# Self and cross attention: the next group's row normalisation begun three steps sooner and spread over more steps

## The chip, the cores and the metric

The kernel runs on one core of a Trainium2 chip. The metric is the time of one execution on the device, in microseconds (us). Engines are named as in the profile: PE is TensorE's matmuls, PEld its weight loads, DVE is VectorE, ACT is ScalarE, POOL is GpSimd, SP is SyncE (here it only starts DMAs). Each engine runs its own instructions strictly in program order and waits for the others by semaphores.

## The reference

The input x has 128 sequences of 64 tokens with 160 channels, 8192 tokens in all; the context has 256 channels. Four stages follow one another:

```python
# stage "ip": attention over a text context and 20 heads of 8, out @ Wo.T + bo + residual
x = _L0_xattn_ref(x, ctx_2048, ...)
# stages "self", "cross", "ff"; 20 heads of 64, INNER = 1280
n = _layer_norm(x, ln1_g, ln1_b)
x = x + _attention(n, n, a1_wq, a1_wk, a1_wv, a1_wo, a1_bo)
n = _layer_norm(x, ln2_g, ln2_b)
x = x + _attention(n, context, a2_wq, a2_wk, a2_wv, a2_wo, a2_bo)
x = _geglu_ff(_layer_norm(x, ln3_g, ln3_b), ff_w1, ff_b1, ff_w2, ff_b2) + x

def _layer_norm(x, g, b):
    m = jnp.mean(x, axis=-1, keepdims=True)
    v = jnp.mean(jnp.square(x - m), axis=-1, keepdims=True)
    return (x - m) * jax.lax.rsqrt(v + EPS) * g + b
```

The row normalisation of the title is `_layer_norm`. Everything is float32; projections are made of several matmuls of rounded parts ("hi", "lo", "rem").

## The kernel before, in words

The tokens are cut into 16 groups (`GROUPS`) of 512 tokens, each as 4 tiles of 128 rows (`TILES`). Each of the four stages runs over all 16 groups before the next one begins; between stages x lies in DRAM.

The self and cross stages share the function `attention`. For each group every engine runs a body of ten steps, s = 0 to 9 (`UNITS`), one step for each of ten units of softmax work. The work is pipelined by hand: in step s PE projects queries, keys and values of slice s, computes the scores of unit s-2, transposes the probabilities of unit s-4 and multiplies by the values for unit s-5 (`back(g, s, n)` names the unit n steps back, which in the first steps belongs to the group before). In step s DVE and POOL both treat unit s-2: DVE takes the maximum of the scores (L365), subtracts it (L373), and once ACT has made the exponential (L391) it sums it (L379) and inverts the sum (L387). POOL then multiplies by the inverse (`sm.normalise`, L407) into `sm_prob`; despite its name this is the softmax's division and not the row normalisation. In steps 4 and 5 the output projection of the group before is made on PE (`project_out`, L885) and added to x on DVE (L588).

The row normalisation of group g+1 is made inside the body of group g, a chain of six parts:

- `statistics` on DVE (L509, L512, L513), tile by tile, two tiles in step 5 and two in step 6;
- `inverse_root` on POOL (L520, L522), in step 6, after that step's L407;
- `normalise` of `Norm` on DVE (L531), two tiles in step 7 and two in step 8, into `ln_hat`;
- `affine` on POOL, in step 8, after that step's L407: `ln_hat` times the gain (L540), plus the shift into the first 128 columns of `ln_n` (L545), and plus the shift into the other 128 columns of `ln_n`, where the last 32 channels stand four times (L548, "the copies").

In step 0 of the next body PE computes the scores of the last body's unit 8 (L853), and then turns `ln_n` (`turn`, `Norm.transpose`, L557). Each of the two turns waits for both halves of `ln_n`: `pe.wait_ge(self.ready, 2 * g + 2)`. From there ACT rounds the result (`round_hi`, L563), DVE makes the remainders (`rest_lo`, L569 and L572), and only then can PE begin the first query projection of the group (L803). In the cross stage PE also turns the context in step 0 (L905), once before this group's `rest_lo` is needed and once after waiting for it.

SP loads x for the group after next once `ln_hat` of the next one is complete (`load`, L489). In group 0 from step 4 on, and in groups 1 and 15, ACT and DVE also split the next stage's weights, one piece per step (`Splitter`, L156, L164, L167).

In the ff stage and at the end of the ip stage the same parts are called at other places, which stay as they are.

Of the kernel before, what the change touches and what calls it, by code (L numbers as in the profile page):

```python
# [49 lines left out]
GROUPS = TOKENS // GROUP  # L50
# [13 lines left out]
def back(g, u, n):  # L64

    return (g, u - n) if u >= n else (g - 1, u - n + UNITS)


def real(g):

    return not (isinstance(g, int) and g < 0)


def over_groups(engine, body):

    body(0, True, False, True)
    body(1, True, True, True)
    with engine.Fori(2, GROUPS - 1) as g:
        body(g, True, True, True)
    body(GROUPS - 1, True, True, False)  # L80
    body(GROUPS, False, True, False)
# [341 lines left out]
class Norm:  # L423
# [100 lines left out]
    def normalise(self, dve, g, t):  # L524
        g = g + self.normed
        if t == 0:
            dve.wait_ge(self.root, g + 1)
            dve.wait_ge(self.var, TILES * (g + 1))
            if real(g - 1):
                dve.wait_ge(self.ready, 2 * g)  # L530
        dve.tensor_scalar(self.hat[:, t, :], self.x[:, t, :], self.mv[:, t, 0:1], self.rstd[:, t:t + 1],  # L531
                          ALU.subtract, ALU.mult).then_inc(self.hatted, 1)

    def affine(self, pool, g):

        which = (self.phase + (isinstance(g, int) and g == GROUPS)) % 2
        gain, shift = self.gains[which], self.shifts[which]
        g = g + self.normed
        pool.wait_ge(self.hatted, TILES * (g + 1))
        pool.tensor_tensor(self.hat[:], self.hat[:], gain[:].unsqueeze(1).broadcast_to([P, TILES, DIM]),  # L540
                           ALU.mult).then_inc(self.gained, 1)
        pool.wait_ge(self.gained, g + 1)
        if real(g - 1):
            pool.wait_ge(self.turned, 2 * g)
        pool.tensor_tensor(self.n[:, :, 0:P], self.hat[:, :, 0:P],  # L545
                           shift[:, 0:P].unsqueeze(1).broadcast_to([P, TILES, P]), ALU.add)\
            .then_inc(self.ready, 1)
        pool.tensor_tensor(self.n[:, :, P:2 * P].rearrange("p t (c r) -> p t c r", c=COPIES),  # L548
                           self.hat[:, :, P:DIM].unsqueeze(2).broadcast_to([P, TILES, COPIES, REM]),
                           shift[:, P:DIM].unsqueeze(1).unsqueeze(1).broadcast_to([P, TILES, COPIES, REM]),  # L550
                           ALU.add).then_inc(self.ready, 1)
# [39 lines left out]
def attention(nc, tag, loads, ln, weights, following, x_dram, ctx_dram, out_dram, identity, wo, bo, early):  # L591
# [6 lines left out]
    with ExitStack() as ctx:  # L598
# [49 lines left out]
        @block.sync  # L648
        def _(sp):
            def load_ctx(g):  # L650
                if real(g - 1):
                    sp.wait_ge(c_turned, 2 * g)
                sp.dma_start(c_x[:], ctx_in[g]).then_inc(c_arrived, 16)

            def body(g, front, tail, ahead):
                if isinstance(g, int) and g == 0:
                    if cross:
                        load_ctx(0)
                    loads.plain_loads(sp, plain)
                if ahead:  # L660
                    ln.load(sp, x_in, g + 1, g + 1)
                    if cross:
                        load_ctx(g + 1)
                if isinstance(g, int) and g == GROUPS - 1:
                    ln.load(sp, x_out, GROUPS, 0)
                if tail:
                    ln.store(sp, x_out, g - 1)
                if front:
                    ln.load_again(sp, x_in, g)

            over_groups(sp, body)

        @block.gpsimd
        def _(pool):
            pool.wait_ge(loads.loaded, loaded)

            def body(g, front, tail, ahead):
                for s in range(UNITS):
                    if front if s >= 2 else tail:
                        sm.normalise(pool, *back(g, s, 2))  # L680
                    if s == 2 and tail:
                        ln.residual(pool, g - 1)
                    if s == 6 and front:
                        ln.inverse_root(pool, g + 1)
                    if s == 8 and front:
                        ln.affine(pool, g + 1)

            over_groups(pool, body)

# [69 lines left out]
        @block.vector  # L759
        def _(dve):  # L760
            def body(g, front, tail, ahead):
                for s in range(UNITS):
                    splitter.at(g, s, lambda n: splitter.rest_lo(dve, n), behind=1)
                    if s in (4, 5) and tail:
                        ln.add(dve, sm.y, g - 1, 2 * (s - 4))
                    if front if s >= 2 else tail:
                        sm.maximum(dve, *back(g, s, 2))
                        sm.shift(dve, *back(g, s, 2))
                    if s == 0 and front:
                        for part in range(2):  # L770
                            ln.rest_lo(dve, sm.proj, g, part)
                    if s == 0 and front and cross:
                        for c in range(2):
                            dve.wait_ge(c_rounded, 2 * g + c + 1)
                            dve.tensor_tensor(c_lo[:, c, :], c_bank[c][:], c_hi[:, c, :].bitcast(F32),
                                              ALU.subtract).then_inc(c_split, 1)
                    if s in (4, 5) and tail:
                        ln.add(dve, sm.y, g - 1, 2 * (s - 4) + 1)
                    if front if s >= 2 else tail:
                        sm.add_up(dve, *back(g, s, 2))  # L780
                        sm.invert(dve, *back(g, s, 2))
                    if front and s in (5, 6):
                        for t in (2 * (s - 5), 2 * (s - 5) + 1):
                            ln.statistics(dve, g + 1, t)
                    if front and s in (7, 8):
                        for t in (2 * (s - 7), 2 * (s - 7) + 1):
                            ln.normalise(dve, g + 1, t)

            over_groups(dve, body)

        @block.tensor
# [788 lines left out]
```

## Time and profile before

| what | us |
|---|---|
| median of 3 runs (3123.0 to 3125.39) | 3123.85 |
| the profiled execution's own time | 3123.6 |
| its span, first to last instruction | 3121.8 |
| PE busy in the span | 2934.8 (94%) |
| DVE busy | 1783.5 (57%) |
| ACT busy | 1621.7 (52%) |
| POOL busy | 1177.7 (38%) |

The profile is that of one execution; 1.8 us of its time lie outside the span. Times in the rows are counted from the span's start. In a timeline's row the first number is the start, the second the duration (of all that the row merges, where it ends in x2 or more); in square brackets stands how long the engine had been idle before it, and who released it. The ip stage fills about the first 780 us, the self stage 780 to 1740, the cross stage 1740 to 2850, the ff stage the rest.

### The profile page before, as it was taken

The numbers are of one execution on the slowest core, as the hardware profiler recorded it, in microseconds if no ns is written. First come the engines' busy times: TensorE is split into PE (matmuls) and PEld (weight loads), VectorE is DVE, ScalarE is ACT, GpSimd is POOL, SyncE is SP. The second block draws the span as 40 slices with busy tenths as digits, with TensorE's granted clock in tenths as the row PEclk, the third lists the DMA queues.
The fourth block names the chain that finished last, engine by engine and source line by source line (L and its number), as shares of the span: only waits on it lengthen the run. The fifth ranks groups of instructions, "written<-read, shape, count | busy, mean of one in ns | idle before, by whom it ended". The sixth has DMA issues, their size and how long they took to land. (4 is left out here: it accounts for less than half of the span.)

```text
span 3121.8 us, 91720 instructions
## 1 busy us (share of the span) xinstructions
PE 2934.8 (94%) x37120; PEld 2372.8 (76%) x37120; DVE 1783.5 (57%) x3573; ACT 1621.7 (52%) x3022; POOL 1177.7 (38%) x839
## 2 busy tenths in 40 slices
PE   6789898986999999999999999999999999999999
PEld 4566666664787887888888778888888888887888
DVE  7988888888555445445446344444444444444554
ACT  4555555553655556556556455555555555553222
POOL 4576777775223223223223122222222222223433
PEclk9999999999999999999999999999999999999999
DMA  2111011101110000000001200000100000001221
GB/s 70 40 40 40 20 40 40 40 21 42 51 36 19 15 23 19 15 23 19 14 23 30 63 26 28 21 21 21 30 21 25 28 21 21 21 23 32 64 62 48
DMA packets 132899, 97.77 MB, mean 31 GB/s; under 512 B 5088, under 2 KB 132576, under 8 KB 132576
## 3 DMA queue, kind: packets, MB, share of 16 engines
q1 hardware_dynamic: 123936, 82.98, 9.4%
q10 hardware_dynamic: 8640, 9.70, 1.1%
q8 instruction: 297, 4.87, 0.7%
q14 instruction: 26, 0.21, 0.0%
HBM read 71.70 MB, written 20.97 MB: 30 GB/s over the span
## 5 line engine op out<-in xcount | busy, mean ns | idle before, releaser
L302 POOL TENSOR_TENSOR ip_sm_prob<-ip_sm_e,ip_sm_factor 128x1024 f32<-128x1024 f32 x160 | 414.6, 2591 | 224.7 <-DVE ip_sm_factor L262 205.9
L407 POOL TENSOR_TENSOR cross_sm_prob<-cross_sm_e,cross_sm_inverse 128x512 f32<-128x512 f32 x160 | 167.2, 1045 | 832.1 <-DVE cross_sm_inverse L387 825.2
L407 POOL TENSOR_TENSOR self_sm_prob<-self_sm_e,self_sm_inverse 128x512 f32<-128x512 f32 x160 | 167.3, 1046 | 670.0 <-DVE self_sm_inverse L387 670.0
L379 DVE TENSOR_REDUCE cross_sm_total<-cross_sm_e 128x8 f32<-128x512 f32 x160 | 109.3, 683 | 193.0 <-ACT cross_sm_e L391 193.0
L276 ACT ACTIVATE ip_sm_e<-ip_sm_e 128x512 f32<-128x512 f32 x160 | 101.1, 632 | 207.2 <-DVE ip_sm_e L245 206.5
L1166 DVE TENSOR_TENSOR ip_diagonal<-ip_keys,ip_mask 128x1024 f32<-128x1024 f32 x144 | 205.7, 1429 | 3.6 <-ACT ip_keys L1272 3.6
L315 PEld LDWEIGHTS ip_sm_turned<-identity_sb,ip_sm_prob 128*128 128x128 f32 x1280 | 141.0, 144 | 85.0 <-issue 74.4
L1436 PE MATMUL ip_sm_scores<-ip_diagonal,ip_queries 128*64 128x256 f32 x1280 | 185.7, 414 | 13.2 <-DVE ip_diagonal L1166 8.4
L315 PE MATMUL ip_sm_turned<-identity_sb,ip_sm_prob 128*128 128x128 f32 x1280 | 179.3, 284 | 19.6 <-ACT ip_sm_probT L283 16.5
L365 DVE TENSOR_REDUCE cross_sm_top<-cross_sm_scores 128x8 f32<-128x512 f32 x160 | 110.4, 690 | 148.1 <-PE cross_sm_scores L853 144.1
L885 PE MATMUL self_sm_y<-self_wo,self_outs 128*128 128x160 f32 x1280 | 186.6, 301 | 1.0 <-DVE ln_xo L588 1.0
L885 PEld LDWEIGHTS self_sm_y<-self_wo,self_outs 128*128 128x128 f32 x1280 | 182.4, 192 | 6.7 <-issue 1.4
L885 PE MATMUL cross_sm_y<-cross_wo,cross_outs 128*128 128x160 f32 x1280 | 184.5, 299 | 1.1 <-DVE ln_xo L588 1.0
L885 PEld LDWEIGHTS cross_sm_y<-cross_wo,cross_outs 128*128 128x128 f32 x1280 | 180.2, 190 | 7.0 <-issue 1.4
L379 DVE TENSOR_REDUCE self_sm_total<-self_sm_e 128x8 f32<-128x512 f32 x160 | 109.5, 684 | 128.7 <-ACT self_sm_e L391 128.6
L721 ACT ACTIVATE cross_outs<-cross_sm_out 128x512 f32<-128x512 f32 x160 | 95.8, 599 | 159.4 <-PE cross_sm_out L873 159.4
L721 ACT ACTIVATE self_outs<-self_sm_out 128x512 f32<-128x512 f32 x160 | 95.6, 597 | 158.4 <-PE self_sm_out L873 158.3
L704 ACT ACTIVATE cross_keys<-cross_sm_proj 128x512 f32<-128x512 f32 x160 | 95.6, 598 | 156.9 <-PE cross_sm_proj L821 156.9
L365 DVE TENSOR_REDUCE self_sm_top<-self_sm_scores 128x8 f32<-128x512 f32 x160 | 110.1, 688 | 101.6 <-PE self_sm_scores L853 94.3
L588 DVE TENSOR_TENSOR ln_xo<-cross_sm_y,ln_xr 128x160 f32<-128x160 f32 x64 | 20.8, 325 | 232.9 <-PE cross_sm_y L885 232.9
L1436 PEld LDWEIGHTS ip_sm_scores<-ip_diagonal,ip_queries 128*64 128x64 f32 x1280 | 84.2, 145 | 87.3 <-issue 59.9
L1025 ACT ACTIVATE ff_gate<-ff_gate_p,ff_b_sb 128x512 f32<-128x512 f32 x80 | 55.1, 689 | 174.9 <-PE ff_gate_p L1085 174.9
(194 smaller groups left out, 8000.0 us busy)
## 6 DMA issues: line engine op xcount, KB each, us to landing
x<-ln_xo SPq DMA_DIRECT2D x48, 320.0 KB, 2.5
ln_x<-x SPq DMA_DIRECT2D x48, 320.0 KB, 3.0
ln_xr<-x SPq DMA_DIRECT2D x48, 320.0 KB, 3.2
ip_c_x<-in_ctx SPq DMA_DIRECT2D x16, 512.0 KB, 4.8
cross_c_x<-in_ctx SPq DMA_DIRECT2D x16, 512.0 KB, 3.8
ip_x<-in_x SPq DMA_DIRECT2D x16, 320.0 KB, 4.2
ln_xr<-in_x SPq DMA_DIRECT2D x16, 320.0 KB, 3.5
out<-ln_xo SPq DMA_DIRECT2D x16, 320.0 KB, 2.4
```

The source lines that it names most:

```text
L276: act.activation(self.e[u % 2][:], self.e[u % 2][:], ACT.Exp, scale=scale).then_inc(self.exped, 1)
L302: pool.tensor_tensor(self.prob[r][:].rearrange("p k (b j) -> p k b j", b=2), self.e[r][:].unsqueeze(2).broadcast_to([P, BLOCKS, 2, 64]), s ...
L315: last = pe.transpose(self.turned[half][:, k * P:(k + 1) * P], self.prob[u % 2][:, 4 * half + k, :], identity[:])
L365: dve.tensor_reduce(self.top[:, u % 2, :, :], self.scored_keys(), axis=AX.X, op=ALU.max).then_inc(self.topped, 1)
L379: dve.tensor_reduce(self.total[:, u % 2, :, :], self.e[u % 2][:], axis=AX.X, op=ALU.add)\
L407: pool.tensor_tensor(self.prob[r][:], self.e[r][:], self.inverse[:, r, :, :].unsqueeze(3).broadcast_to([P, 2, 4, 64]), ALU.mult).then_inc( ...
L704: act.activation(keys[s % RING][:], sm.proj[(s + 1) % 2][:], ACT.Copy).then_inc(k_in, 1)
L721: act.activation(outs[:, u, :].rearrange("p (k b i) -> p k b i", k=4, b=2), sm.out[:, :, 0:256].rearrange("p b (k i) -> p k b i", k=4), AC ...
L885: last = pe.matmul(sm.y[:, 0:DIM], outs[:, 2 * w + z, block], wo_sb[:, u, :], start=u == 0, stop=u == UNITS - 1)
L1025: act.activation(gate[j % 2][:], psg[j % 2][:], ACT.Gelu, bias=b1_sb[:, FF_CHUNKS + j:FF_CHUNKS + j + 1]).then_inc(gelued, 1)
L1166: engine.tensor_tensor(diagonal[u % 2][:], seqs.unsqueeze(2).broadcast_to([P, 4, 4, 64]), mask_sb[:, q, :].unsqueeze(1).unsqueeze(3).broad ...
L1436: last = pe.matmul(sm.scores[u % 2][b * 64:(b + 1) * 64, i * 256:(i + 1) * 256], queries[:, q // 4, first:first + 64], diagonal[u % 2][:, ...
```

## The change

The parts are called sooner, and `affine` is cut into its three instructions, which are called in three steps. `affine` itself stays as a function of the three, for the ip and ff stages.

| part | engine | steps before | steps now |
|---|---|---|---|
| statistics | DVE | 5, 6 | 2, 3 |
| inverse root | POOL | 6 | 4 |
| normalise | DVE | 7, 8 | 5, 6 |
| times gain | POOL | 8 | 7 |
| plus shift, first half | POOL | 8 | 8 |
| plus shift, the copies | POOL | 8 | 9 |

```diff
+    def multiply_gain(self, pool, g):
+        gain, _ = self.vectors_of(g)
         g = g + self.normed
         pool.wait_ge(self.hatted, TILES * (g + 1))
         pool.tensor_tensor(self.hat[:], self.hat[:], gain[:].unsqueeze(1).broadcast_to([P, TILES, DIM]),
                            ALU.mult).then_inc(self.gained, 1)
+
+    def add_shift(self, pool, g):
...
         pool.wait_ge(self.gained, g + 1)
         if real(g - 1):
             pool.wait_ge(self.turned, 2 * g)
         pool.tensor_tensor(self.n[:, :, 0:P], self.hat[:, :, 0:P],
                            shift[:, 0:P].unsqueeze(1).broadcast_to([P, TILES, P]), ALU.add)\
             .then_inc(self.ready, 1)
+
+    def add_shift_copies(self, pool, g):
...
-                    if s == 6 and front:
+                    if s == 4 and front:
                         ln.inverse_root(pool, g + 1)
+                    if s == 7 and front:
+                        ln.multiply_gain(pool, g + 1)
                     if s == 8 and front:
-                        ln.affine(pool, g + 1)
+                        ln.add_shift(pool, g + 1)
+                    if s == 9 and front:
+                        ln.add_shift_copies(pool, g + 1)
...
+                    if front and s in (2, 3):
+                        for t in (2 * (s - 2), 2 * (s - 2) + 1):
+                            ln.statistics(dve, g + 1, t)
                     if front and s in (5, 6):
                         for t in (2 * (s - 5), 2 * (s - 5) + 1):
-                            ln.statistics(dve, g + 1, t)
-                    if front and s in (7, 8):
-                        for t in (2 * (s - 7), 2 * (s - 7) + 1):
                             ln.normalise(dve, g + 1, t)
```

On POOL, in the self stage's loop body, the stretch from step 7 to the end of step 9 reads before as follows; L407 is the softmax's division of steps 7, 8 and 9.

```order
L407 TENSOR_TENSOR self_sm_prob<-self_sm_e,self_sm_inverse 128x512
L404 REGISTER_ALU
L407 TENSOR_TENSOR self_sm_prob<-self_sm_e,self_sm_inverse 128x512
L540 TENSOR_TENSOR ln_hat<-ln_hat,ln_gain 128x640
L544 REGISTER_ALU
L545 TENSOR_TENSOR ln_n<-ln_hat,ln_shift 128x4x128
L548 TENSOR_TENSOR ln_n<-ln_hat,ln_shift 128x4x128
L404 REGISTER_ALU
L407 TENSOR_TENSOR self_sm_prob<-self_sm_e,self_sm_inverse 128x512
L78 REGISTER_ALU
L78 COMPARE_AND_BRANCH
```

The same stretch now (L540 has become L548, L545 has become L557, and the copies' L548 has become L563):

```order
L407 TENSOR_TENSOR self_sm_prob<-self_sm_e,self_sm_inverse 128x512
L548 TENSOR_TENSOR ln_hat<-ln_hat,ln_gain 128x640
L404 REGISTER_ALU
L407 TENSOR_TENSOR self_sm_prob<-self_sm_e,self_sm_inverse 128x512
L556 REGISTER_ALU
L557 TENSOR_TENSOR ln_n<-ln_hat,ln_shift 128x4x128
L404 REGISTER_ALU
L407 TENSOR_TENSOR self_sm_prob<-self_sm_e,self_sm_inverse 128x512
L563 TENSOR_TENSOR ln_n<-ln_hat,ln_shift 128x4x128
L78 REGISTER_ALU
L78 COMPARE_AND_BRANCH
```

The gain has moved ahead of step 8's division, and the copies have moved behind step 9's division, to the end of the body. Cross has the same order under its own names.

On DVE, in the self stage's first body, the end of step 8 and step 9 read before (L531 is the row normalisation of the last two tiles, L164 a piece of the weight splitting):

```order
L387 RECIPROCAL self_sm_inverse<-self_sm_total 128x8
L531 TENSOR_SCALAR ln_hat<-ln_x,ln_mv,ln_rstd 128x160 x2
L164 TENSOR_TENSOR cross_w_rem<-self_stage,cross_w_rem 32x320 x2
L365 TENSOR_REDUCE self_sm_top<-self_sm_scores 128x8
L373 TENSOR_TENSOR self_sm_e<-self_sm_scores,self_sm_top 128x512
L379 TENSOR_REDUCE self_sm_total<-self_sm_e 128x8
```

and now:

```order
L387 RECIPROCAL self_sm_inverse<-self_sm_total 128x8
L164 TENSOR_TENSOR cross_w_rem<-self_stage,cross_w_rem 32x320 x2
L365 TENSOR_REDUCE self_sm_top<-self_sm_scores 128x8
L373 TENSOR_TENSOR self_sm_e<-self_sm_scores,self_sm_top 128x512
L379 TENSOR_REDUCE self_sm_total<-self_sm_e 128x8
```

DVE has no work of the row normalisation left behind step 6.

## Rows read from the trace of the kernel before

**Rows 1.** The page, busy time of each engine.

```profile
PE 2934.8 (94%) x37120; PEld 2372.8 (76%) x37120; DVE 1783.5 (57%) x3573; ACT 1621.7 (52%) x3022; POOL 1177.7 (38%) x839
```

**Rows 2.** Waits, self stage: who waited for whom, us in total, times, longest.

```profile
PE self_sm_proj L557 <- POOL ln_n L548: 17.9, 14, 1.5
PE self_sm_proj L803 <- DVE ln_hi L572: 10.5, 16, 1.8
```

**Rows 3.** Waits, cross stage.

```profile
PE cross_sm_proj L905 <- DVE ln_hi L572: 16.4, 15, 3.1
PE cross_sm_proj L557 <- POOL ln_n L548: 0.2, 1, 0.2
```

**Rows 4.** Timeline of a self group's end and the next one's beginning.

```profile
1061.93 0.62 ACT L391 ACTIVATE self_sm_e<-self_sm_e 128x512 f32<-128x512 f32 x1
...
1062.71 0.69 PE L853 MATMUL self_sm_scores<-self_keys,self_queries 64*64 64x64 f32 x32
...
1063.26 1.26 POOL L548 TENSOR_TENSOR ln_n<-ln_hat,ln_shift 128x512 f32<-128x512 f32 x1
1063.31 0.20 DVE L387 RECIPROCAL self_sm_inverse<-self_sm_total 128x8 f32<-128x8 f32 x1
...
1064.48 1.04 POOL L407 TENSOR_TENSOR self_sm_prob<-self_sm_e,self_sm_inverse 128x512 f32<-128x512 f32 x1
...
1064.67 1.06 PE L557 MATMUL self_sm_proj<-identity_sb,ln_n 128*128 128x128 f32 x8 [1.26 <-POOL ln_n L548]
1065.33 1.08 ACT L563 ACTIVATE ln_hi<-self_sm_proj 128x512 fp32r<-128x512 f32 x2 [1.80 <-PE self_sm_proj L557]
...
1067.44 0.50 PE L803 MATMUL self_sm_proj<-ln_hi,self_w_hi 128*128 128x512 f32 x1 [0.49 <-DVE ln_hi L572]
```

**Rows 5.** Timeline of a cross group's end and the next one's beginning.

```profile
2005.25 0.69 PE L853 MATMUL cross_sm_scores<-cross_keys,cross_queries 64*64 64x64 f32 x32
...
2005.38 0.20 DVE L387 RECIPROCAL cross_sm_inverse<-cross_sm_total 128x8 f32<-128x8 f32 x1
2005.67 1.04 POOL L407 TENSOR_TENSOR cross_sm_prob<-cross_sm_e,cross_sm_inverse 128x512 f32<-128x512 f32 x1
2005.88 1.09 PE L557 MATMUL cross_sm_proj<-identity_sb,ln_n 128*128 128x128 f32 x8
...
2006.57 1.08 ACT L563 ACTIVATE ln_hi<-cross_sm_proj 128x512 fp32r<-128x512 f32 x2 [0.61 <-PE cross_sm_proj L557]
...
2006.83 0.69 DVE L373 TENSOR_TENSOR cross_sm_e<-cross_sm_scores,cross_sm_top 128x512 f32<-128x512 f32 x1
2007.43 0.68 DVE L569 TENSOR_TENSOR ln_lo<-cross_sm_proj,ln_hi 128x512 fp32r<-128x512 f32 x1
```

**Rows 6.** All copies into `ln_n`: ns min/median/max, first and last start.

```profile
L548 POOL TENSOR_TENSOR ln_n<-ln_hat,ln_shift x48: 1262/1286/1512, 752.8 to 3093.6; 128x512 f32<-128x512 f32 x48
```

**Rows 7.** Timeline of DVE, ACT and PE at the self stage's first group end.

```profile
817.68 1.31 DVE L531 TENSOR_SCALAR ln_hat<-ln_x,ln_mv,ln_rstd 128x160 f32<-128x160 f32 x2
...
819.03 2.25 DVE L164 TENSOR_TENSOR cross_w_rem<-self_stage,cross_w_rem 32x320 fp32r<-32x320 f32 x2
...
822.88 0.78 PE L853 MATMUL self_sm_scores<-self_keys,self_queries 64*64 64x64 f32 x32 [2.18 <-DVE self_sm_e L373]
...
823.78 1.94 PE L557 MATMUL self_sm_proj<-identity_sb,ln_n 128*128 128x128 f32 x8
```

**Rows 8.** Busy us of each engine by stretch, granted clock (PEclk), DMA.

```profile
1004.00:1068.00 64.00, 60.49 (x962) 50.87 (x955) 32.97 (x69) 37.54 (x68) 19.54 (x19) 1.00 0.07 17
...
1742.00:1743.00 1.00, 0.00 (x0) 0.00 (x0) 0.96 (x2) 0.03 (x1) 0.00 (x0) 1.00 0.80 269
1743.00:1744.00 1.00, 0.00 (x0) 0.00 (x0) 0.00 (x0) 0.00 (x0) 0.00 (x0) 1.00 0.96 282
...
1745.00:1746.00 1.00, 1.00 (x6) 0.90 (x5) 0.35 (x1) 0.82 (x2) 0.00 (x0) 0.50 0.97 285
...
1748.00:1749.00 1.00, 1.00 (x5) 0.77 (x5) 0.00 (x0) 0.08 (x1) 0.00 (x0) 0.82 1.12 353
```

More of the change, by code:

```diff
@@ L532, in normalise, with vectors_of @@
                           ALU.subtract, ALU.mult).then_inc(self.hatted, 1)
+    def vectors_of(self, g):
+        which = (self.phase + (isinstance(g, int) and g == GROUPS)) % 2
+        return self.gains[which], self.shifts[which]
     def affine(self, pool, g):
-        which = (self.phase + (isinstance(g, int) and g == GROUPS)) % 2
-        gain, shift = self.gains[which], self.shifts[which]
+        self.multiply_gain(pool, g)
+        self.add_shift(pool, g)
+        self.add_shift_copies(pool, g)
+    def multiply_gain(self, pool, g):
+        gain, _ = self.vectors_of(g)
         g = g + self.normed
@@ L541, in affine @@
                            ALU.mult).then_inc(self.gained, 1)
+    def add_shift(self, pool, g):
+        _, shift = self.vectors_of(g)
+        g = g + self.normed
         pool.wait_ge(self.gained, g + 1)
@@ L547, in affine @@
             .then_inc(self.ready, 1)
+    def add_shift_copies(self, pool, g):
+        _, shift = self.vectors_of(g)
         pool.tensor_tensor(self.n[:, :, P:2 * P].rearrange("p t (c r) -> p t c r", c=COPIES),
```

## The prediction

> **What bounds the kernel now.** I read the page's busy shares first. PE is busy 94% of the span [rows 1], so a change to DVE's and POOL's order matters only where PE waits for them. The list of waits of each attention stage says where that is. In the self stage PE waited 17.9 us in all, 14 times and never over 1.5, for POOL's copies (L548) before it turned `ln_n`, and 10.5 us for DVE's remainder L572 behind the same turn [rows 2]. In the cross stage it waited for the copies once, for 0.2 us, and 16.4 us in 15 waits for L572 [rows 3]. So the chain at a group's boundary (copies, turn, ACT's rounding, DVE's remainders, first projection) sets the pace in both stages. In self it begins with a wait of about 1.27 us; in cross PE arrives just as the copies are done.
>
> The timeline of a boundary shows the order on POOL. In self the copies run from 1063.26 to 1064.52, the division L407 of step 9 follows at 1064.48, and the turn starts at 1064.67, 0.15 after the copies' end [rows 4]. PE had finished its last work, the scores, at 1062.71 + 0.69 = 1063.40. In cross the division starts at 2005.67 and the turn at 2005.88 [rows 5]. Before the change the copies are thus ahead of step 9's division, and the turn does not depend on that division at all.
>
> **The change part by part.** Instructions are the same in kind and number; nothing is removed. What counts is the order.
>
> *Statistics, inverse root, normalise, gain, first half of the shift.* They come two to three steps sooner. All of them lay off the path already: what the turn waited for was the last item, not the first. In steps 2, 3, 5 and 6 the two statistics or two normalise instructions take the place behind the inverse that they had in 5 to 8, beside the same matmuls. I cost them at nothing. Their cover is PE's own work in a step; without it they would cost at most the 1.31 us that a pair of L531 takes [rows 7]. SP's load of x waits for `ln_hat` and is issued two steps sooner, and what it brings is wanted only from step 2 of the next body on. Zero.
>
> *The copies, moved behind step 9's division.* POOL runs in order, so the copies, and with them both turns, now wait for the division of step 9, and this waits for DVE's inverse of step 9. When does the inverse come? In self it starts at 1063.31 and takes 0.20 [rows 4], so it is done at 1063.51. It comes no sooner in the new kernel: its sum waits for ACT's exponential (1061.93 [rows 4]), which stands behind ACT's key eviction, that is behind PE. So the division can start at about 1063.55 (before it stood behind the copies until 1064.48), 0.93 sooner. It takes 1.04, and POOL's next instruction starts 0.04 before the shown end of the last (1063.26 + 1.26 against 1064.48), so the copies start at 1064.55 and with 1.26 to 1.29 us [rows 6] end at about 1065.82. The turn follows 0.15 later, at 1065.97 where it was at 1064.67: 1.3 us later. Everything to L803 hangs on the turn (ACT's L563 starts 0.66 behind it, PE still waits 0.49 for L572 [rows 4]), and behind it PE has no slack. Cost 1.3 us a boundary.
>
> In cross the inverse is done at 2005.58 [rows 5]. Division from 2005.62 to 2006.66, copies from 2006.62 to 2007.91 (1.29), turn at 2008.06, against 2005.88: 2.18 later. A little is absorbed: DVE's L569 began at 2007.43, as DVE's own L373 ended, while ACT's rounding, of two pieces in 1.08 from 2006.57, had the first ready at about 2007.14 [rows 5]. That slack is 0.3. Cost 2.18 - 0.3 = 1.9 us a boundary.
>
> *How many boundaries.* Sixteen groups make 15 boundaries a stage. The first of each stage is different, since DVE is behind with the weight splitting there: PE waited 2.18 us for L373 at 822.88, which stood behind L531 (1.31) and L164 (2.25) [rows 7]. The change takes the L531 pair out from there, which lets DVE start up to 1.31 sooner and pays for part of the later copies. I take 0 for each first boundary, with -1.3 and +2.2 as its ends. At a stage's end the last copies are needed only after the drain.
>
> *The sum.* Self 14 x 1.3 = 18.2; cross 14 x 1.9 = 26.6; first boundaries 0. Together 44.8 us. Against the profiled execution: 3123.6 + 44.8 = 3168.4. This execution lies 0.25 us under the median of 3123.85, so the same number holds for the median: 3168 us, 1.4% slower.
>
> *Bounds.* A self boundary costs between 1.2 (copies at their 1.262 minimum) and 1.55 (their 1.512 maximum [rows 6]); a cross one between 1.6 (all the slack found, and the short copies) and 2.2 (none). The sum of the ends is 14 x 2.8 - 2.6 = 36.6 and 14 x 3.75 + 4.4 = 56.9, so 3160 to 3180 for this case alone.
>
> **The rivals.**
>
> *The clock falls too.* The self turn now finds PE idle for 1.27 + 1.3 = 2.6 us. Over a whole self group with its 1.27 us wait the granted clock stayed at 1.00 [rows 8], and that speaks against it. For it: at the start of the cross stage PE was idle through 1742 to 1744, and from 1745 the clock stood at 0.50, the 1.2 GHz level, still 0.82 in the slice from 1748 [rows 8]. That is about 3.4 us at half speed, and with PE always busy costs 1.7 us each time. At all 14 self boundaries it would be 24 us: 3168 + 24 = 3192. At some of them, less. The Trainium skill ("TensorE: Matmul & The Clock Gate", section "HAM oscillation") says that a gap which recurs between bursts of matmuls can make each burst start cold; by that rule this rival's 3192 would be the time rather than 3168. The one trace at hand agrees for the longer gap and shows no fall for the shorter.
>
> *Cross absorbs its part.* If in cross the later turn vanished in slack that I don't see, for instance in the 16.4 us that PE waits for L572 anyway [rows 3], only self's 18.2 would stay: 3142. Against it: that wait is itself at the end of the chain that begins with the turn, so it moves along and gives nothing.
>
> *Faster: the copies are ready sooner.* If the turn found `ln_n` ready, the 17.9 us of rows 2 would go: 3123.6 - 17.9 = 3106. The mechanism would be step 9's inverse coming early enough for division and copies to end before PE is through with its scores. The point from which it decides: division 1.00, copies 1.26 and the turn's 0.15 must fit before 1063.40, so the inverse would have to be done by about 1061.0. It was done at 1063.51 [rows 4], and its exponential began only at 1061.93, behind PE's keys. With the L531 pair gone from step 8 DVE is freer in step 9, but not before the exponential; I see no way to 2.5 us.
>
> *Nothing changes.* If POOL's copies did not in fact stand behind the division, or the two effects cancelled, the time would stay at 3124. The order of instructions shows them behind it, so there is nearly nothing for it.
>
> **How the numbers follow.** Forecast 75%; clock falls at a good part of the boundaries 12%; cross absorbs 5%; faster 4%; nothing 4%. The range takes in the forecast's own 3160 to 3180 and reaches to the clock's 3192 above, and a little below for costs that I took too high: 3155 to 3192. A difference of 0.2%, 6 us, is about what a measurement of this kernel can tell from none. Faster by more than that 4%, within it 4%, slower 92%.
>
> **What would show it.** Right: the wait of the turn L557 for the copies grows in self from 17.9 to about 36 us, and appears in cross with some 14 waits of about 2.1, near 30 us; POOL's order at the boundary is division, then copies, with the turn 0.15 behind the copies; the span of a self group grows by 1.3 us and that of a cross group by 1.9; ip and ff don't change; PE's busy time is the same and only its idle time grows. The clock rival shows as a granted clock under 1.00 in the self stage just after the turns, and longer matmuls. The absorbed cross shows as the wait at L557 in cross with the wait for L572 shrunk by as much. I would be wrong if step 9's inverse came 2 us earlier against PE's keys than now, or if the boundary were not on the path, that is if PE's waits grew and the group's period did not.

## The result

| | before | changed |
|---|---|---|
| median, us (6 runs each) | 3122.8 (3119.93 to 3125.39) | 3196.61 (3185.27 to 3201.25) |
| ratio to before | 1 | 1.0233, 95% interval 1.0221 to 1.0245 |
| span of the profiled execution, us | 3121.8 | 3197.6 |
| mean granted clock of TensorE | 0.983 | 0.966 |

The changed kernel is 2.3% slower. The prediction said slower, 3168 us, with a range up to 3192; the time lies 4.6 us above the range. It named the place and both waits to within 0.1 us, and it missed the size: about 30 us come from TensorE's clock, which it held for 12% likely and at 14 of the 28 places. The six executions of the changed kernel spread over 16 us and those before over 5.5; the fastest of the changed ones, 3185.27 us, also had the highest mean clock, 0.971.

Of the changed kernel's page, the busy line that answers to [rows 1] and the clock in 40 slices:

```profile
PE 2973.3 (93%) x37120; PEld 2407.8 (75%) x37120; DVE 1787.9 (56%) x3573; ACT 1625.0 (51%) x3022; POOL 1176.8 (37%) x839
...
PEclk8999999998999999999999999999999999999999
```

PE is busy for 38.5 us longer with the same 37120 matmuls. That alone is a sign that something besides waiting was added: a wait makes idle time, and only slower matmuls make busy time. The slices of the clock line are too coarse to show it; the mean clock is what gives it away.

Waits of the self stage, then of the cross stage, in the changed kernel (who waited for whom, us in total, times, longest); they answer to [rows 2] and [rows 3]. The copies are L563 now, the turn L572, the remainder L587:

```profile
PE self_sm_proj L572 <- POOL ln_n L563: 40.1, 15, 3.5
...
PE self_sm_proj L822 <- DVE ln_hi L587: 1.4, 1, 1.4
...
PE cross_sm_proj L572 <- POOL ln_n L563: 32.7, 15, 3.0
...
PE cross_sm_proj L924 <- DVE ln_hi L587: 1.0, 2, 0.7
```

The wait for the copies grew from 17.9 to 40.1 us in self and from 0.2 to 32.7 us in cross. The waits for the remainder shrank in the list, from 10.5 to 1.4 and from 16.4 to 1.0 us: not since DVE was sooner, but mostly since PE was slower and had not got through its work when the remainder came (with the clock held, in a run below, they were 9.1 and 11.3 us).

Timeline of a self boundary in the changed kernel (start, duration, engine and instruction, in brackets the idle time before it), to be laid beside [rows 4]:

```profile
1376.85 0.62 ACT L391 ACTIVATE self_sm_e<-self_sm_e 128x512 f32<-128x512 f32 x1
...
1377.63 0.69 PE L872 MATMUL self_sm_scores<-self_keys,self_queries 64*64 64x64 f32 x32
...
1378.23 0.20 DVE L387 RECIPROCAL self_sm_inverse<-self_sm_total 128x8 f32<-128x8 f32 x1
1378.51 1.04 POOL L407 TENSOR_TENSOR self_sm_prob<-self_sm_e,self_sm_inverse 128x512 f32<-128x512 f32 x1 [2.23 <-DVE self_sm_inverse L387]
...
1379.51 1.26 POOL L563 TENSOR_TENSOR ln_n<-ln_hat,ln_shift 128x512 f32<-128x512 f32 x1
...
1380.92 1.06 PE L572 MATMUL self_sm_proj<-identity_sb,ln_n 128*128 128x128 f32 x8 [2.60 <-POOL ln_n L563]
...
1382.68 1.11 PE L418 MATMUL self_sm_turned<-identity_sb,self_sm_prob 128*128 128x128 f32 x4
...
1383.69 0.79 PE L822 MATMUL self_sm_proj<-ln_hi,self_w_hi 128*128 128x512 f32 x1
```

POOL sat idle for 2.23 us with the copies ready to be made, waiting for the division's input; then came division, copies, turn. The turn starts 2.60 us after PE's scores ended, against 1.27 before. The second thing to see is below the turn: L418 took 1.11 us here, and L822 0.79 against 0.50. The L418 of the boundary of [rows 4], in the kernel before:

```profile
1066.29 0.66 PE L418 MATMUL self_sm_turned<-identity_sb,self_sm_prob 128*128 128x128 f32 x4
```

The same in cross, beside [rows 5]:

```profile
2543.65 0.69 PE L872 MATMUL cross_sm_scores<-cross_keys,cross_queries 64*64 64x64 f32 x32
...
2544.06 1.04 POOL L407 TENSOR_TENSOR cross_sm_prob<-cross_sm_e,cross_sm_inverse 128x512 f32<-128x512 f32 x1 [3.16 <-DVE cross_sm_inverse L387]
...
2545.06 1.26 POOL L563 TENSOR_TENSOR ln_n<-ln_hat,ln_shift 128x512 f32<-128x512 f32 x1
...
2546.46 1.94 PE L572 MATMUL cross_sm_proj<-identity_sb,ln_n 128*128 128x128 f32 x8 [2.12 <-POOL ln_n L563]
2547.58 0.60 ACT L578 ACTIVATE ln_hi<-cross_sm_proj 128x512 fp32r<-128x512 f32 x1 [3.23 <-PE cross_sm_proj L572]
```

Here the turn itself takes 1.94 us where it took 1.09. The granted clock says why. Busy time of PE, PEld, DVE, ACT and POOL in stretches of the changed kernel, then the clock (the third number from the end): two in self behind the turn at 1380.92, three in cross around the turn at 2546.46, and one whole group of each stage, from turn to turn:

```profile
1383.00:1384.00 1.00, 1.00 (x5) 0.70 (x4) 0.69 (x2) 1.00 (x3) 0.00 (x0) 0.50 0.00 0
1384.00:1385.00 1.00, 1.00 (x3) 0.81 (x3) 0.83 (x2) 0.51 (x1) 0.00 (x0) 0.50 0.00 0
...
2546.00:2547.00 1.00, 0.54 (x3) 0.57 (x4) 0.00 (x0) 0.00 (x0) 0.32 (x1) 0.64 0.00 0
2547.00:2548.00 1.00, 1.00 (x7) 1.00 (x6) 0.00 (x0) 0.42 (x1) 0.00 (x0) 0.50 0.00 0
2548.00:2549.00 1.00, 1.00 (x6) 0.85 (x4) 0.69 (x1) 0.75 (x2) 0.00 (x0) 0.50 0.00 0
...
1319.48:1380.92 61.44, 58.85 (x896) 49.54 (x897) 29.50 (x62) 34.63 (x62) 17.13 (x16) 0.97 0.07 18
...
2546.46:2618.15 71.69, 69.06 (x949) 58.50 (x949) 30.89 (x64) 36.43 (x64) 17.12 (x16) 0.98 0.08 23
```

and one whole group of each stage in the kernel before:

```profile
1123.80:1182.94 59.14, 57.38 (x897) 48.42 (x897) 29.43 (x63) 34.49 (x62) 17.15 (x17) 1.00 0.07 19
2005.88:2074.44 68.56, 67.56 (x953) 57.15 (x949) 30.70 (x64) 36.35 (x65) 17.19 (x17) 1.00 0.09 24
```

At 27 of the 28 boundaries behind the first of each stage the clock goes to 0.50, the 1.2 GHz level, for some microseconds, near the idle gap's end or shortly behind it. A self group takes 61.44 us instead of 59.14, a cross group 71.69 instead of 68.56: 2.3 and 3.1 us more. PE's busy time in them grew by 1.5 us each, its idle time by only 0.8 and 1.6, since slower matmuls also fill a part of the waits that follow.

The one exception is a boundary in cross, with the same gap as its neighbours. Its turn, and the whole group from it:

```profile
1974.30 1.06 PE L572 MATMUL cross_sm_proj<-identity_sb,ln_n 128*128 128x128 f32 x8 [2.13 <-POOL ln_n L563]
...
1974.30:2044.76 70.46, 67.56 (x948) 57.15 (x949) 30.90 (x64) 36.39 (x64) 17.12 (x16) 1.00 0.08 23
```

This group kept its clock at 1.00 and took 70.46 us. So within one execution the low clock costs a cross group 1.2 us, and the later turn alone the other 1.9.

### The profile page after: what moved, and what is told of

The parts are those of the page before. It is cut to its first block and busy times, and to the rows that moved or that the text cites. A ratio compares the mean times of both kernels' runs of the same rounds, so it can differ in the third digit from the quotient of the medians.

```text
span 3197.6 us, 91720 instructions
## 1 busy us (share of the span) xinstructions
PE 2973.3 (93%) x37120; PEld 2407.8 (75%) x37120; DVE 1787.9 (56%) x3573; ACT 1625.0 (51%) x3022; POOL 1176.8 (37%) x839
## 5 line engine op out<-in xcount | busy, mean ns | idle before, releaser
L407 POOL TENSOR_TENSOR cross_sm_prob<-cross_sm_e,cross_sm_inverse 128x512 f32<-128x512 f32 x160 | 167.4, 1046 | 879.7 <-DVE cross_sm_inverse L387 879.7
L407 POOL TENSOR_TENSOR self_sm_prob<-self_sm_e,self_sm_inverse 128x512 f32<-128x512 f32 x160 | 167.6, 1047 | 708.7 <-DVE self_sm_inverse L387 708.7
```

The costliest lines, as they stand in the source:

```text
L407: pool.tensor_tensor(self.prob[r][:], self.e[r][:], self.inverse[:, r, :, :].unsqueeze(3).broadcast_to([P, 2, 4, 64]), ALU.mult).then_inc( ...
```

## The experiments

All times are medians; "before" was run beside each set and gave 3124.4 us in the first and 3122.4 us in the second.

### Copies in step 8

All parts stay at their new, sooner steps, except that the copies are called in step 8 again, ahead of step 9's division.

```diff
                         ln.add_shift(pool, g + 1)
-                    if s == 9 and front:
                         ln.add_shift_copies(pool, g + 1)
```

> The changed kernel with the copies called in step 8, right behind the first half of the shift and ahead of step 9's division; all earlier parts stay two to three steps sooner. Theory (the whole loss comes from the copies standing behind step 9's division): the turn finds ln_n ready in both stages, PE never waits for the copies, the clock stays at 1.00, and the self wait of 1.27 us goes too; but DVE's maximum and subtraction of unit 8, which end at about 1065.3 in the boundary that was read, then hold DVE's remainder, so a self boundary gains about 0.7 us and not 1.27: 3123 - 14 x 0.7 = 3113. Rival A: the full 1.27 comes back, 3105. Rival B: the sooner parts cost something themselves (DVE's row normalisation in steps with the output projection, or PE waiting for DVE in steps 3 and 6): 3125 or more, with waits of PE in the middle of a group.

Measured: 3113.93 us, ratio 0.9966 (0.9952 to 0.9979). So the position of one POOL instruction decides between 2.3% slower and 0.3% faster. Whole groups from turn to turn, self and cross:

```profile
1179.73:1238.15 58.42, 57.36 (x901) 48.40 (x896) 29.39 (x63) 34.55 (x63) 17.16 (x16) 1.00 0.07 19
...
2134.85:2203.42 68.57, 67.56 (x955) 57.15 (x949) 30.80 (x64) 36.42 (x65) 17.16 (x17) 1.00 0.08 24
```

The clock is at 1.00, cross is as before, and a self group takes 58.42 us, 0.72 less than before, the 0.7 that was expected. Why not the whole 1.27? The boundary's timeline in this kernel:

```profile
1121.28 1.09 PE L572 MATMUL self_sm_proj<-identity_sb,ln_n 128*128 128x128 f32 x8
...
1122.57 0.69 DVE L373 TENSOR_TENSOR self_sm_e<-self_sm_scores,self_sm_top 128x512 f32<-128x512 f32 x1
...
1123.18 0.68 DVE L584 TENSOR_TENSOR ln_lo<-self_sm_proj,ln_hi 128x512 fp32r<-128x512 f32 x1
...
1123.89 0.69 DVE L587 TENSOR_TENSOR ln_hi<-self_sm_proj,ln_hi 64x512 fp32r<-64x512 f32 x1
...
1124.64 0.51 PE L821 MATMUL self_sm_proj<-ln_hi,self_w_hi 128*128 128x512 f32 x1 [1.06 <-DVE ln_hi L587]
```

The turn follows PE's scores at once, but DVE's remainder L584 now follows its own subtraction L373 and no longer ACT's rounding. The wait at the turn (1.27) is gone, and 0.57 of it is back as a longer wait for the remainder (1.06 against 0.49 in [rows 4]).

### Only the copies moved

The kernel before, with the copies behind step 9's division and nothing else moved.

```diff
                     if s == 8 and front:
-                        ln.affine(pool, g + 1)
+                        ln.multiply_gain(pool, g + 1)
+                        ln.add_shift(pool, g + 1)
+                    if s == 9 and front:
+                        ln.add_shift_copies(pool, g + 1)
```

> The kernel before with one edit: the copies moved behind step 9's division; statistics, inverse root, normalise, gain and first half of the shift at their old steps. Theory: all of the loss is in this edit, 3197 (3190 to 3202), with idle gaps of PE at the turn of 2.6 us in self and 2.1 us in cross. Rival (the sooner parts carry a part of the loss): below 3185. In the first boundary of each stage, where DVE still has its two row normalisation instructions ahead of the weight splitting, the turn may be up to 1.3 us later than in the changed kernel: +3 at most.

Measured: 3193.56 us, ratio 1.0228 (1.0212 to 1.0243). This one edit brings the whole loss. POOL and PE at a self boundary of this kernel:

```profile
1376.82 1.04 POOL L407 TENSOR_TENSOR self_sm_prob<-self_sm_e,self_sm_inverse 128x512 f32<-128x512 f32 x1 [0.28 <-DVE self_sm_inverse L387]
1377.82 1.26 POOL L563 TENSOR_TENSOR ln_n<-ln_hat,ln_shift 128x512 f32<-128x512 f32 x1
1379.23 1.06 PE L572 MATMUL self_sm_proj<-identity_sb,ln_n 128*128 128x128 f32 x8 [2.59 <-POOL ln_n L563]
```

Gain and first half of the shift are made late here, yet the turn's wait is 2.59 us against 2.60: POOL is idle for 0.28 us instead of 2.23 ahead of the division, and this is all the sooner parts had brought. In this run's profiled execution 5 of the 14 cross gaps of 2.12 us left the clock at 1.00, against 1 of 14 in the changed kernel.

### PE kept busy before the turn

The changed kernel, with 16 transposes ahead of the first turn whose result is overwritten by the turn.

```diff
+                    if part == 0:
+                        for _ in range(16):
+                            pe.transpose(sm.proj[0][:, 0:P], identity[:], identity[:])
```

> The changed kernel, in which PE makes 16 transposes of the identity into the still unused bank of the first turn ahead of it, about 1.8 us of work that lies inside the time it would otherwise idle there. Theory (28 us of the loss is the granted clock, which falls because PE is idle before the turn): the clock stays at 1.00 in self and cross, the groups' periods go from 61.4 and 71.7 to 60.4 and 70.6 us, and the time to 3168. Rival (the slower matmuls behind the turn have another cause than PE's idle time): no change, 3197.

Measured: 3166.83 us, ratio 1.0141 (1.0126 to 1.0157). PE does more work and the kernel is 29.8 us faster than the changed one. A self boundary, then whole groups of self and cross:

```profile
1187.61 1.97 PE L917 MATMUL self_sm_proj<-identity_sb 128*128 128x128 f32 x16
...
1188.87 1.26 POOL L563 TENSOR_TENSOR ln_n<-ln_hat,ln_shift 128x512 f32<-128x512 f32 x1
...
1190.18 1.09 PE L572 MATMUL self_sm_proj<-identity_sb,ln_n 128*128 128x128 f32 x8 [0.61 <-POOL ln_n L563]
```

```profile
1129.74:1190.18 60.44, 59.34 (x912) 50.13 (x912) 29.50 (x62) 34.56 (x62) 17.13 (x16) 1.00 0.06 18
...
2167.86:2238.28 70.42, 69.48 (x964) 58.88 (x964) 30.91 (x64) 36.41 (x64) 17.13 (x16) 1.00 0.08 23
```

The two waits for the remainder, self then cross, in this kernel:

```profile
PE self_sm_proj L822 <- DVE ln_hi L587: 9.1, 16, 1.4
...
PE cross_sm_proj L927 <- DVE ln_hi L587: 11.3, 15, 1.1
```

The copies are as late as in the changed kernel, but in these groups the clock stays at 1.00. The groups take 60.44 and 70.42 us: 1.3 and 1.86 more than before, which are the 1.3 and 1.9 of the prediction's sum. The loss of 73.8 us is thereby parted in two: 44.0 from the later turn (3166.83 - 3122.8; 42.4 against the 3124.4 of its own set), 29.8 from the clock. The cross group of the changed kernel that kept its clock, with no transposes added, took 70.46 us, the same to 0.04.

### The first turn waits for its half alone

The changed kernel with a finer wait: turn 0 needs only the first half of `ln_n`.

```diff
-        pe.wait_ge(self.ready, 2 * g + 2)
+        pe.wait_ge(self.ready, 2 * g + 1 + part)
```

> The changed kernel, in which the first turn waits only for the first half of ln_n, and the second turn for the copies. Theory: the first turn starts when PE is through with its scores, the idle time is cut in two pieces of which the longer is about 2.1 us in self and 1.6 us in cross, and the second turn starts at the copies' end as the first did, which ends 0.5 us sooner: 28 x 0.5 = 14 us less. If the clock then holds, 3197 - 28 - 14 = 3155; if it falls as often as now, 3183. Rival (the first turn isn't what the chain waits for, all hangs on the second): 3190 or more.

Measured: 3163.85 us, ratio 1.013 (1.0115 to 1.0146), between the two numbers. Two self groups and a cross group, and the idle gap in each stage:

```profile
1189.05:1249.88 60.83, 58.82 (x903) 49.66 (x897) 29.41 (x63) 34.77 (x63) 17.13 (x16) 0.97 0.07 18
1310.91:1370.67 59.76, 57.55 (x903) 48.40 (x897) 29.41 (x63) 34.66 (x63) 17.13 (x16) 1.00 0.07 18
2239.24:2309.02 69.78, 67.74 (x953) 57.12 (x948) 30.81 (x64) 36.49 (x65) 17.10 (x17) 1.00 0.08 23
```

```profile
1252.54 0.63 PE L572 MATMUL self_sm_proj<-identity_sb,ln_n 128*128 128x128 f32 x4 [2.01 <-POOL ln_n L563]
...
2311.23 0.63 PE L572 MATMUL cross_sm_proj<-identity_sb,ln_n 128*128 128x128 f32 x4 [1.55 <-POOL ln_n L563]
```

With a gap of 1.55 us in cross the clock held. With one of 2.01 us in self it fell in 10 of 13 groups (60.83 us, 0.97) and held in 3 (59.76 us, 1.00), in one and the same execution. The length of the gap alone therefore does not decide it. The two self groups differ by 1.07 us, which is the price of one fall there.

### All three POOL instructions in step 7

The kernel with the copies in step 8, with `affine` whole in step 7 instead.

```diff
                     if s == 7 and front:
-                        ln.multiply_gain(pool, g + 1)
-                    if s == 8 and front:
-                        ln.add_shift(pool, g + 1)
-                        ln.add_shift_copies(pool, g + 1)
+                        ln.affine(pool, g + 1)
```

> The kernel with the copies in step 8, but with all three instructions of gain and shift in step 7. Theory (once the copies end before PE is through with its scores, sooner buys nothing): 3114, the same periods of 58.4 and 68.6 us. Rival (division of step 8 now starts later behind the three, and PE's transposition of it two steps on comes late): above 3120.

Measured: 3113.51 us, ratio 0.9964 (0.9951 to 0.9977), the same as with the copies in step 8. The copies end about 2.8 us sooner still and nobody is there to use it.

### The first query projection waits part by part

The kernel with the copies in step 8. In self, the first projection's first three matmuls need DVE's first remainder alone (L584), only the fourth the second (L587).

```diff
-                    pe.wait_ge(ln.split, 2 * (g + ln.normed) + 2)
+                    pe.wait_ge(ln.split, 2 * (g + ln.normed) + (2 if cross else 1))
...
                 for n, (w, moving) in enumerate(parts):
+                    if u == 0 and n == 3 and not cross:
+                        pe.wait_ge(ln.split, 2 * (g + ln.normed) + 2)
```

> The kernel with the copies in step 8, and in the self stage the first query projection's first three matmuls wait for DVE's first remainder alone, only the fourth for the second remainder. In the run with the copies in step 8 a self boundary had PE idle for 1.06 us before that projection, waiting for the second remainder, 0.71 us after the first. Theory (the boundary now hangs on DVE's remainders): the projection starts 0.7 us sooner and its first three matmuls just fill the time until the second remainder is there, 14 x 0.7 = 10 us: 3114 - 10 = 3104. Rival (what follows, ACT's eviction of the queries behind its exponential and copy, takes the wait over): 3111 to 3114.

Measured: 3102.19 us, ratio 0.9933 (0.9919 to 0.9947): the fastest version, 11.7 us under the one it builds on (11.3 under the one with all three in step 7, of the same set). The boundary and a whole self group:

```profile
1119.30 0.68 DVE L584 TENSOR_TENSOR ln_lo<-self_sm_proj,ln_hi 128x512 fp32r<-128x512 f32 x1
...
1120.04 0.51 PE L823 MATMUL self_sm_proj<-ln_hi,self_w_hi 128*128 128x512 f32 x1 [0.33 <-DVE ln_lo L584]
```

```profile
1117.40:1175.12 57.72, 57.39 (x902) 48.34 (x897) 29.41 (x63) 34.53 (x63) 17.16 (x16) 1.00 0.07 19
```

PE's wait at the projection is 0.33 instead of 1.06 us and the group 57.72 instead of 58.42. Of its 57.72 us PE is idle for 0.33, so little more is to be had from PE's waits in a self group.

## Why the prediction was wrong

*What bounds the kernel, and the copies behind the division.* Right. The forecast was: inverse no sooner against PE's keys, division, copies, turn 0.15 behind them, PE idle for 2.6 us in self. Measured 2.60 in self and 2.12 in cross (about 2.1 was forecast). With the clock held by other means the groups grew by 1.3 and 1.86 us and the time to 3166.83, against the forecast 1.3, 1.9 and 3168.

*The sooner parts cost nothing.* Right within what these runs tell: with only the copies moved the time is 3193.56, with everything moved 3196.61, and the clock fell at four cross boundaries fewer in the former's profile.

*The first boundary of each stage at 0.* In the self stage it cost a little more. From the stage's first turn (778.12 before, 777.26 after) to the turn of its third group (887.27 and 890.19) the time grew from 109.15 to 112.93 us, by 3.8, of which an ordinary boundary takes 2.3; 1.5 are left, within the stated bounds of -1.3 to +2.2. Not all of that need be the boundary's: the stage's first turn took 1.06 us before and 1.94 after, so the two executions entered the stage at different clocks. In cross the same stretch went from 128.50 us (1740.28 to 1868.78) to 131.40 (1771.81 to 1903.21), by 2.9, about one ordinary boundary, so its first one cost nothing. The wait for the copies at these two boundaries was 3.5 and 3.0 us, which is why the totals, 40.1 and 32.7, lie above the forecast's 36 and 30.

*The clock.* This is the step that failed. The rival was there with its mechanism and was given 12%, at 14 self boundaries and with 1.7 us each. In truth the clock fell at all 14 of these self boundaries and at 13 of the 14 in cross. What argued against it was a row in which PE's wait was 1.27 us and the clock 1.00 [rows 8]; that row says nothing of a gap twice as long, and I should have let the two rows, a fall after about 3 us and none after 1.27, stand as bounds with 2.6 nearer to the upper one. The trace of the kernel before even held a nearer case, in lines that [rows 7] show: behind PE's idle 2.18 us at 822.88 the turn took 1.94 us, where at the other self boundaries it took 1.06. Its windows, in the kernel before:

```profile
823.00:824.00 1.00, 0.87 (x33) 0.71 (x33) 0.57 (x1) 1.00 (x3) 0.63 (x1) 0.68 0.19 34
824.00:825.00 1.00, 1.00 (x6) 1.00 (x6) 0.56 (x3) 0.82 (x3) 0.57 (x1) 0.50 0.46 136
```

So a fall behind a gap shorter than the 2.6 us to come was on hand, and the prediction weighed only the gaps of about 3 and of 1.27 us. For cross I did not even ask, since the rows there showed no wait before; the forecast's own 2.1 us of new idle time should have been put beside the same two rows. On the price the error went the other way: 1.7 us supposed PE busy with work on the path through all of the low stretch. In the self timeline above PE would wait for DVE in a part of it in any case (L587 ends at 1383.63, L822 starts at 1383.69), and only what comes from L822 on is lost. Measured are 61.44 - 60.44 = 1.0 us in self and 71.69 - 70.42 = 1.3 us in cross. At 14 boundaries each that is 32 us, near the 29.8 of the comparison. The forecast's 3168 plus 28 falls at these prices would have been 3200. What makes the clock fall at one gap and not at an equal one stays open.

The Trainium skill ("TensorE: Matmul & The Clock Gate", section "HAM oscillation") was cited for gaps that recur between bursts and make each burst start cold. The trace of the changed kernel agrees in the main: 0.50 within 2 us of the turn's start, at 27 of 28 boundaries. In self, though, most bursts did not start cold: the turn at 1380.92 took its usual 1.06 us, and the clock fell only behind it. By that rule the rival's number would have been the better forecast; with its own price of 1.7 us and self alone it gave 3192.

*The chances.* Slower was given 92%. The range ended where the clock's rival ended in self alone; it should have reached to the same rival in both stages.

## What to carry to other kernels

Before moving an instruction later within an in-order engine, ask what it is put behind: here one copy behind one division moved the turn's input behind the latest result of the step. A new wait of TensorE on the path has two prices, the wait and the slower matmuls after it; if a trace shows one gap length at which the clock held and one at which it fell, a new gap between them belongs into the range with its full price at every place where it recurs. Go through all gaps of the trace for this, not only the two that come to hand: here one of 2.18 us with a fall behind it was overlooked. And when a wait is taken away, look up what is next behind it: here 0.7 of 1.27 us was gained, and a finer wait on the next releaser brought as much again.

## What the runs showed of the hardware

The granted clock fell behind gaps of PE shorter than the 3 us that the prediction had in view. In the changed kernel it fell behind all 14 gaps of 2.6 us or a little more in self and behind 13 of 14 of 2.1 us in cross; in the kernel with only the copies moved behind 9 of 14 of 2.12 us; in the kernel with the finer turn behind 10 of 13 of 2.01 us. It fell behind none of the recurring gaps of 1.55, 1.27 and 1.06 us.

The length of one gap does not decide by itself. Equal gaps went both ways within one execution. Near the end of the changed kernel's ip stage PE was idle for 3.28 us before 762.65 and the clock stayed at 1.00, while near the end of the self stage before the change, where PE also had other gaps, it fell about 1.5 us behind one of 1.63 us (before 1719.62). What else enters was not tested.

Short matmuls with no use for their result, 1.97 us of them in a gap of 2.6 us, kept the clock at 1.00 at the boundaries and made the kernel 29.8 us faster.
